# Routed expert tiles that finish their own rows: residual sum, layer norm and scatter to the output inside the tile loop

## The edit

`slots_y` and the gathers go. A new buffer `slots_s` holds, for each slot, x plus the shared expert's result and in a 257th column the number of the token. It is filled first with zeros and numbers over 2^20 (14 stores), then by seven indirect scatters of GpSimd behind those of `slots_x`. For each tile SyncE loads the 128 rows of `slots_s`; VectorE adds them to the down projection, copies the token numbers out as integers, takes mean and variance and, with the power from GpSimd, the normalised rows; GpSimd scatters these straight to the output by token number, leaving out numbers beyond the last token. All tiles but the last use one set of buffers (`fin[0]`, `ids[:, 0]`), the last one another.

```diff
@@ -63,7 +63,7 @@
 
         bank = [ctx.enter_context(nc.psum_tensor(f"bank{j}", [128, 512], F32)) for j in range(8)]
         slots_x = nc.dram_tensor("slots_x", (ROUTED_TILES * TILE, C), F32, kind="Internal").ap()
-        slots_y = nc.dram_tensor("slots_y", (ROUTED_TILES * TILE, C), F32, kind="Internal").ap()
+        slots_s = nc.dram_tensor("slots_s", (ROUTED_TILES * TILE, C + 1), F32, kind="Internal").ap()
 
 
         ident = sb("ident", [128, 128])
@@ -82,7 +82,8 @@
         xT = x2T
         ugs = sb("ugs", [128, KC, 2 * HID])
         dns = sb("dns", [128, HT, C])
-        zeros = sb("zeros", [128, C])
+        blank = sb("blank", [128, C + 1])
+        ids = sb("ids", [128, 2], U32)
 
 
         UG, DN = KC * 2 * HID, HT * C
@@ -169,13 +170,14 @@
         hr = mid[:, 0, 0:HID]
         hrT = spent[:, 2 * C:2 * C + HID].rearrange("p (k n) -> p k n", k=HT)
         gr = p2_all[:, 2 * C:2 * C + HID]
-        yr = p2_all[:, 0:C]
-        ysh = v2_all[:, 0:NT * C].rearrange("p (b n) -> p b n", b=NT)
-        ygat = xres
-        mv3 = used[:, 640:640 + 2 * NT].rearrange("p (b e) -> p b e", e=2)
-        st3 = used[:, 704:704 + 6 * NT].rearrange("p (b e) -> p b e", e=6)
-        ve3 = used[:, 816:816 + NT]
-        rs3 = used[:, 832:832 + NT]
+        zr = p2_all[:, 0:C]
+        shared_r = p2_all[:, 4 * C:5 * C + 1]
+        fin = [p2_all[:, j * C:(j + 1) * C] for j in (6, 7)]
+        ysh = v2_all[:, 0:NT * (C + 1)].rearrange("p (b n) -> p b n", b=NT)
+        mv3 = used[:, 640:642]
+        st3 = used[:, 704:710]
+        ve3 = used[:, 816:818]
+        rs3 = used[:, 832:834]
 
 
         pause = sem("pause")
@@ -215,11 +217,12 @@
         lgt_sb = sem("lgt_sb")
         s_logit, s_route, s_incl, s_eload = sem("s_logit"), sem("s_route"), sem("s_incl"), sem("s_eload")
         sh_gu, sh_g, sh_h, sh_y, sh_ysb = (sem(n) for n in ("sh_gu", "sh_g", "sh_h", "sh_y", "sh_ysb"))
-        scattered, gathered = sem("scattered"), sems("gathered", NT)
-        xs_loaded, ys_stored = sem("xs_loaded"), sem("ys_stored")
-        xst_pe, xst_sb, gu_pe, g_sb, h_sb, ht_pe, ht_sb, yr_pe, yr_sb = (
-            sem(n) for n in ("xst_pe", "xst_sb", "gu_pe", "g_sb", "h_sb", "ht_pe", "ht_sb", "yr_pe", "yr_sb"))
-        sum3, stats3, aggr3, ve3s, rstd3, done3, stored = sem("sum3"), sem("stats3"), sem("aggr3"), sem("ve3s"), sem("rstd3"), sem("done3"), sem("stored")
+        scattered, tokens, shared_out = sem("scattered"), sem("tokens"), sem("shared_out")
+        xs_loaded, shared_in = sem("xs_loaded"), sem("shared_in")
+        xst_pe, xst_sb, gu_pe, g_sb, h_sb, ht_pe, ht_sb, yr_pe = (
+            sem(n) for n in ("xst_pe", "xst_sb", "gu_pe", "g_sb", "h_sb", "ht_pe", "ht_sb", "yr_pe"))
+        sum3, ids_sb, stats3, aggr3, ve3s, rstd3, done3, stored = (
+            sem(n) for n in ("sum3", "ids_sb", "stats3", "aggr3", "ve3s", "rstd3", "done3", "stored"))
 
         PE_S1, PE_J1, PE_T1, PE_U1, PE_W1 = bank[0:2], bank[2:4], bank[4], bank[5:7], bank[7]
         PE_S2, PE_V2, PE_M2 = bank[0:STRIPS], bank[5], bank[6]
@@ -269,9 +272,9 @@
 
             sp.wait_ge(consts, 3)
             for t in range(ROUTED_TILES):
-                sp.dma_start(slots_x[t * TILE:(t + 1) * TILE, :], zeros[:]).then_inc(zeroed, 16)
-            for t in range(FEWEST_TILES, ROUTED_TILES):
-                sp.dma_start(slots_y[t * TILE:(t + 1) * TILE, :], zeros[:]).then_inc(zeroed, 16)
+                sp.dma_start(slots_x[t * TILE:(t + 1) * TILE, :], blank[:, 0:C]).then_inc(zeroed, 16)
+            for t in range(ROUTED_TILES):
+                sp.dma_start(slots_s[t * TILE:(t + 1) * TILE, :], blank[:]).then_inc(zeroed, 16)
             def load_ctx(b):
                 sp.wait_ge(v_pe, (b - 2) * KT + KT)
                 sp.dma_start(ctxT[:, b % 2], a["ctxT"][b]).then_inc(ctx_loaded[b % 2], 16)
@@ -287,34 +290,34 @@
             def load_tile(t):
                 sp.dma_start(xs, slots_x[bass.ds(t * TILE, TILE), :]).then_inc(xs_loaded, 16)
 
-            def store_tile(t):
-                sp.wait_ge(yr_sb, t + 1)
-                sp.dma_start(slots_y[bass.ds(t * TILE, TILE), :], yr).then_inc(ys_stored, 16)
+            def load_shared(t):
+                sp.dma_start(shared_r, slots_s[bass.ds(t * TILE, TILE), :]).then_inc(shared_in, 16)
 
             sp.wait_ge(scattered, 16 * NT)
             load_tile(0)
             sp.wait_ge(xst_pe, 1)
             load_tile(1)
+            sp.wait_ge(shared_out, 16 * NT)
+            load_shared(0)
             tiles = routed_tiles(sp)
             with sp.Fori(0, tiles - 2) as t:
                 sp.wait_ge(xst_pe, t + 2)
                 load_tile(t + 2)
-                store_tile(t)
-            store_tile(tiles - 2)
-            store_tile(tiles - 1)
-            flat = out.rearrange("b s c -> (b s) c").rearrange("(t p) c -> p t c", p=TILE)
-            parts = ((0, 4), (4, 6), (6, NT))
-            for start, end in parts:
-                sp.wait_ge(done3, end)
-                sp.dma_start(flat[:, start:end], ygat[:, start:end]).then_inc(stored, 16)
-            sp.wait_ge(stored, 16 * len(parts))
+                sp.wait_ge(ids_sb, t + 1)
+                load_shared(t + 1)
+            sp.wait_ge(ids_sb, tiles - 1)
+            load_shared(tiles - 1)
+            sp.wait_ge(stored, tiles * 16)
+            sp.sem_inc(pause, 1)
 
 
         @block.gpsimd
         def _(g):
             g.memset(ident[:], 0.0).then_inc(consts, 1)
             g.memset(minus_half[:], -0.5).then_inc(consts, 1)
-            g.memset(zeros[:], 0.0).then_inc(consts, 1)
+            g.memset(blank[:, 0:C], 0.0)
+            g.iota(blank[:, C:C + 1], pattern=[[0, 1]], base=1 << 20, channel_multiplier=1,
+                   allow_small_or_imprecise_dtypes=True).then_inc(consts, 1)
             g.wait_ge(consts, 3)
             g.affine_select(out=ident[:], in_=ident[:], compare_op=ALU.not_equal, fill=1.0, base=0,
                             pattern=[[-1, 128]], channel_multiplier=1).then_inc(consts, 1)
@@ -368,19 +371,36 @@
             g.affine_select(out=upto, in_=ones[:], compare_op=ALU.is_ge, fill=0.0, base=0,
                             pattern=[[1, 128]], channel_multiplier=-1).then_inc(consts, 1)
             g.wait_ge(s_route, ROUTE_SLOTS)
-            g.wait_ge(zeroed, 16 * (ROUTED_TILES + EXTRA_TILES))
+            g.wait_ge(zeroed, 16 * 2 * ROUTED_TILES)
             g.wait_ge(x2_done, NT)
             for b in range(NT):
                 g.indirect_dma_start(slots_x, bass.IndirectOffsetOnAxis(slot[:, b:b + 1], 0), xres[:, b], None).then_inc(scattered, 16)
-            g.wait_ge(ys_stored, routed_tiles(g) * 16)
-            g.sem_inc(pause, 1)
+            g.wait_ge(pv2, SLOTS)
+            g.iota(ysh[:, :, C:C + 1], pattern=[[TILE, NT]], base=0, channel_multiplier=1,
+                   allow_small_or_imprecise_dtypes=True).then_inc(tokens, 1)
+            g.wait_ge(tokens, 1)
             for b in range(NT):
-                g.indirect_dma_start(ygat[:, b], None, slots_y, bass.IndirectOffsetOnAxis(slot[:, b:b + 1], 0)).then_inc(gathered[b], 16)
-            for half in range(2):
-                g.wait_ge(ve3s, half + 1)
-                cut = slice(4 * half, min(4 * half + 4, NT))
-                g.tensor_tensor(rs3[:, cut], ve3[:, cut], minus_half[:].to_broadcast([128, cut.stop - cut.start]), ALU.pow).then_inc(rstd3, 1)
-
+                g.wait_ge(sh_ysb, b + 1)
+                g.indirect_dma_start(slots_s, bass.IndirectOffsetOnAxis(slot[:, b:b + 1], 0), ysh[:, b], None).then_inc(shared_out, 16)
+
+            flat = out.rearrange("b s c -> (b s) c")
+            tiles = routed_tiles(g)
+
+            def root3(t, p):
+                g.wait_ge(ve3s, t + 1)
+                g.tensor_tensor(rs3[:, p:p + 1], ve3[:, p:p + 1], minus_half[:], ALU.pow).then_inc(rstd3, 1)
+
+            def to_out(t, p):
+                g.wait_ge(done3, t + 1)
+                g.sem_inc(pause, 1)
+                g.indirect_dma_start(flat, bass.IndirectOffsetOnAxis(ids[:, p:p + 1], 0), fin[p], None,
+                                     bounds_check=T - 1, oob_is_err=False).then_inc(stored, 16)
+
+            with g.Fori(0, tiles - 1) as t:
+                root3(t, 0)
+                to_out(t, 0)
+            root3(tiles - 1, 1)
+            to_out(tiles - 1, 1)
 
 
         @block.tensor
@@ -844,7 +864,7 @@
                 if first:
                     pe.wait_ge(sh_ysb, NT)
                 else:
-                    pe.wait_ge(yr_sb, t)
+                    pe.wait_ge(sum3, t)
                 for m in range(HT):
                     mm = pe.matmul(YB[:, 0:C], hrT[:, m, :], arena[:, bass.ds(e[m], C)], start=(m == 0), stop=(m == HT - 1))
                 mm.then_inc(yr_pe, 1)
@@ -1344,7 +1364,7 @@
 
             def shared_sum(b):
                 v.wait_ge(sh_y, b + 1)
-                v.tensor_tensor(ysh[:, b], bank[6 + b % 2][:, 0:C], xres[:, b], ALU.add).then_inc(sh_ysb, 1)
```

(54 more changed lines are left out.)

## The computation

```python
logits = x_ @ router.T
idx = jnp.argmax(logits, axis=-1)
onehot = jax.nn.one_hot(idx, router.shape[0], dtype=x.dtype)
u = jnp.einsum('bc,ehc->ebh', x_, up)
g = jnp.einsum('bc,ehc->ebh', x_, gate)
h = jax.nn.silu(g) * u
ye = jnp.einsum('ebh,ech->ebc', h, down)
y = jnp.einsum('ebc,be->bc', ye, onehot)
ys = jax.nn.silu(x_ @ w_gate_s.T) * (x_ @ w_up_s.T) @ w_down_s.T
...
x = _layernorm(x + (y + ys).reshape(b, t, c), axis=-1)
```

## The kernel as it stood

| what | value |
|---|---|
| median of the timed runs | 462.08 us (461.56 to 464.71) |
| profiled execution, its own time | 461.74 us |
| its span | 460.0 us |
| mean granted TensorE clock | 0.981 |
| busy: TensorE, VectorE, ScalarE, GpSimd | 416.0, 242.0, 194.8, 37.8 us |
| last down projection's copy starts (L1375) | 439.24 us |
| first gather starts (L378) | 442.41 us |

### Profiler output for the unedited kernel

One profiled execution on the slowest core, in us unless ns is written; L12 is line 12 of the kernel. 1 busy time (PEld: TensorE's weight loads), 2 busy tenths in 40 slices (PEclk: granted clock), 3 DMA queues, 4 the chain that ended last, 5 costly groups with the idle time before them and its releaser, 6 DMA issues.

```text
span 460.0 us, 8866 instructions
## 1 busy us (share of the span) xinstructions
PE 416.0 (90%) x3119; PEld 294.9 (64%) x3120; DVE 242.0 (53%) x709; ACT 194.8 (42%) x580; POOL 37.8 (8%) x59
## 2 busy tenths in 40 slices
PE   5998999999999988999999999999899999999910
PEld 5865878778786766676666666766654656555510
DVE  1366666656656637575666565757724622222225
ACT  1063353433534528676666656676741010111200
POOL 3010010110101001000010100101000320000043
PEclk9999999999999999999999999999999999999975
DMA  7993000000000102124040406500000120111123
GB/s 257 359 389 107 1 1 1 0 2 1 1 1 1 34 21 119 66 105 167 8 170 3 171 2 216 232 1 1 2 1 0 36 70 11 36 35 46 34 68 114
DMA packets 16137, 33.29 MB, mean 72 GB/s; under 512 B 2096, under 2 KB 10784, under 8 KB 14816
## 3 DMA queue, kind: packets, MB, share of 16 engines
q1 hardware_dynamic: 15152, 30.68, 18.4%
q0 software_dynamic: 672, 1.84, 1.3%
q10 hardware_dynamic: 272, 0.23, 0.2%
HBM read 26.97 MB, written 5.77 MB: 71 GB/s over the span
## 4 chain that ended last, share of the span: by engine, by line
PE 78%; DVE 9%; issue 4%; DMA 3%; POOL 3%; ACT 2%; DVEq 0%; POOLq 0%; SPq 0%; ACTq 0%
PE bank L603 11%; PE bank L405 9%; PE bank L419 6%; PE bank L585 6%; PE bank L475 6%; PE bank L503 5%; PE bank L497 4%; PE bank L825 4%; PE bank L849 3%; PE bank L831 3%; PE bank L462 3%; PE bank L619 3%; PE bank L759 3%; PE bank L436 3%; PE bank L448 2%
## 5 line engine op out<-in xcount | busy, mean ns | idle before, releaser
L1199 DVE CUSTOM_DVE_ANT_0 p<-bank,mask 112x375 f32<-112x375 f32 x128 | 62.8, 546 | 33.7 <-PE bank L585 33.7
L965 ACT ACTIVATE p<-p,nm 112x375 f32<-112x375 f32 x128 | 74.7, 608 | 6.7 <-DVE nm L1199 6.7
L603 PEld LDWEIGHTS bank<-ident,p 112*125 112x125 f32 x384 | 48.9, 187 | 22.5 <-issue 18.0
L972 ACT ACTIVATE pT<-bank 125x336 f32<-125x336 f32 x96 | 42.8, 447 | 47.5 <-PE bank L603 47.5
L603 PE MATMUL bank<-ident,p 112*125 112x112 f32 x384 | 59.6, 287 | 1.3
L405 PE MATMUL bank<-x2T,arena 128*128 128x224 f32 x256 | 54.7, 362 | 5.2 <-DMA arena<-in_wqkv 5.2
L908 ACT ACTIVATE p<-bank,nm 112x112 f32<-112x112 f32 x128 | 43.6, 366 | 18.6 <-DVE nm L1073 18.6
L405 PEld LDWEIGHTS bank<-x2T,arena 128*128 128x128 f32 x256 | 47.9, 196 | 5.2 <-DMA x2T<-in_xT 4.8
L1066 DVE TENSOR_SCALAR arena<-bank 128x448 f32<-128x448 f32 x32 | 20.0, 624 | 28.7 <-PE bank L405 28.6
L585 PE MATMUL bank<-kT,qz 32*112 32x375 f32 x256 | 28.8, 517 | 4.3 <-DVE pT L1207 2.4
L339 POOL TENSOR_TENSOR rstd<-veps,minus_half 128x1 f32<-128x1 f32 x14 | 7.7, 550 | 303.5 <-DVE veps L1099 303.5
(11 more groups left out here) (135 smaller groups left out, 574.9 us busy)
## 6 DMA issues: line engine op xcount, KB each, us to landing
arena<-in_ug SPq DMA_DIRECT2D x8, 1024.0 KB, 6.1
arena<-in_dn SPq DMA_DIRECT2D x8, 512.0 KB, 7.0
mid<-in_ctxT SPq DMA_DIRECT2D x8, 375.0 KB, 3.3
arena<-in_wqkv SPq DMA_DIRECT2D x8, 256.0 KB, 5.1
slots_x<-zeros SPq DMA_DIRECT2D x14, 128.0 KB, 7.2
kT<-slots_x SPq DMA_DIRECT2D x9, 128.0 KB, 2.0
slots_y<-p SPq DMA_DIRECT2D x9, 128.0 KB, 1.7
arena<-in_wqkv SPq DMA_DIRECT2D x2, 512.0 KB, 6.3
```

Source lines behind the costliest of these rows:

```text
L603: mm = pe.transpose(PE_T2[r][0:SK, t * S:(t + 1) * S], p2[i % RING][:, t * SK:(t + 1) * SK], ident[0:S, 0:S])
L965: act.activation(p2[i % RING], p2[i % RING], ACT.Exp, bias=nm2[:, i % H:i % H + 1], scale=-1.0).then_inc(exp2, 1)
L972: act.activation(pT2[0:SK, i % RING], PE_T2[r][0:SK, 0:KT * S].rearrange("p (k n) -> p k n", k=KT), ACT.Copy).then_inc(pt2_act, 1)
L1199: v.tensor_tensor_reduce(p2[i % RING], PE_S2[r][0:S, 0:S2], bias[:], 1.0, 3e38, ALU.add, ALU.min, accum_out=nm2[:, i % H:i % H + 1]).then_ ...
```

## On the chip

New time over old: 0.9763, so faster.

The changed kernel takes 452.35 us (median of 4 runs, 450.34 to 453.58) against 461.85 us, a ratio of 0.9763 with a 95% interval of 0.9728 to 0.9799: 9.5 us faster by the medians. 448.6 us had been forecast, with 445.8 to 453.5 as the range.

A forecast was written before the change was run, and what follows sets the result against it. The prediction took TensorE to set the pace where the change acts, about 5.9 us per expert tile, with a tail free of TensorE work behind it. Sum: 462.1 - 15 + 1.5 = 448.6 us, range 445.8 to 453.5.

The forecast's parts named there:

- The price of the last tile: End of the kernel: the end lies 5.5 to 6.1 us behind the last down projection instead of 20.8.
- The sum with its norm: Last tile on VectorE: sum and norm 2.49 us, with the copy of the ids 2.6 us.
- GpSimd's start of the scatter: Last tile: GpSimd takes 0.3 to 0.9 us to start the scatter to the output.
- The scatter: Last tile: an indirect scatter lands 2.40 us after its start.
- the end behind the landing: Kernel's end, after the last scatter has landed: 0.2 us.
- the whole end: From the last down projection to the kernel's end: about 15 us less than the 20.8 us before.
- The tile loop: Added waits and shared DMA engines around the tiles' loads: 1.5 us given back together.
- The scatters of the shared expert beside the first load of rows: Ahead of the tile loop: these scatters share the DMA engines with that load, costing up to 0.5 us.
- The wait for the seventh of them ahead of the third load: SyncE waits for the shared expert's seventh scatter before its third load: 0 to 1 us.
- SyncE issues the next tile's rows only behind the copy of the ids: Tile loop: each next load of rows comes 0.1 to 0.2 us later, about 1 us over the tiles.
- the ring of one set of buffers: Tile loop: next ids wait for this tile's scatter, 2.6 + 0.6 + 2.4 = 5.6 us, just under 5.9.
- its way to a slower kernel: Tile loop: scatters needing about 5.7 us make the ring 8.3 us, kernel about 467 us; chance of slower 0.02.

## Review

### Why the prediction held in its direction and range, and missed by 3.8 us

**The main cause of the gain is the end of the kernel, which no longer makes a round trip through DRAM.** Before, 20.76 us passed from the copy of the last down projection (439.24) to the end of the span (460.0): a store, a wait, seven gathers issued one behind the other, sums, norms, the output's store. After, it is 6.95 us (444.65 to 451.6), 13.8 us less. With the tile's sums and norms left in the loop, but the rows stored in slot order and gathered at the end, the kernel took 463.74 us, a ratio of 1.0021 to the kernel before, and its end was 21.06 us long (GpSimd stored the rows there and the output left in one store, where SyncE stored rows and three parts before). So it is the scatter in place of store, gathers and output store that pays; the norms had to move into the loop so that it could be done there. Moved alone they bring nothing at the end: what they save behind the gathers (2.8 us) the last tile's norm costs ahead of its store (3.0 us).

**The price of the last tile was put at 5.5 to 6.1 us and is 6.95.** The sum with its norm was forecast at 2.6 us and took 2.53 (444.65 to 447.18). GpSimd's start of the scatter was forecast at 0.3 to 0.9 and took 0.89 (447.18 to 448.07). The scatter was forecast at 2.4 us to landing, which is the median of the nine that the trace shows (2.1 to 4.0). The term that was too small is the end behind the landing, put at 0.2 us; SyncE's last wait is 0.2 us in the kernel before, but 1.1 us here. That is 1.2 us of the 3.8: 15 us had been forecast for the whole end, and it gave 13.8. The Trainium skill, DMA: Bandwidth & Descriptors, "Anatomy of one DMA — SWDGE (gpsimd) path", gives 2.0 us plus the bytes at 436 GB/s for a DMA that GpSimd issues; for 128 KB that makes an estimate of 2.3 us, and the trace's median of 2.4 agrees, but not its longest of 4.0.

**The tile loop was forecast to give back 1.5 us and gave back 2.47, because one scatter came late.** From the first scatter of rows to the last sum it took 78.53 us instead of 76.06, and 77.73 in a second profile of the same kernel, 1.67 more than before. The three terms of the forecast held in size. The scatters of the shared expert beside the first load of rows, put at up to 0.5 us, cost 0.2 (12.5 us from the first scatter to TensorE's first turn of rows instead of 12.3). The wait for the seventh of them ahead of the third load, put at 0 to 1 us, cost 0.3 (5.28 us from the second turn to the third instead of 4.95, and 4.96 with that wait moved to ScalarE's queue). That SyncE issues the next tile's rows only behind the copy of the ids, put at about 1 us, cost 1.1 us in the second profile of the changed kernel and 0.8 in the kernel that gathers its rows back and has no scatters to the output. The first profile has 1.9 there: a scatter that started at 407.58 landed 3.96 us later, the next ids waited 0.91 us for it, the next rows were loaded that much later, and that turn of TensorE took 7.0 us instead of 5.9 to 6.3.

**The step of the prediction that failed here is the ring of one set of buffers.** It was put at 5.6 us a turn, 2.4 of them the scatter, just under the 5.9 of a tile, and so at no cost. With a median landing of 2.4 us it held in most turns. But the scatters landed in anything from 2.1 to 4.0 us, and in the three profiles that had one of 3.7 to 4.0 us, with this order of loads, the tile stage took 48.6 to 48.9 us from the third turn of rows to the last sum, against 47.95 in the one with none above 3.3 and 47.7 in the one without such scatters. The prediction had this path as its way to a slower kernel, with all eight turns late; in the profile one was late enough to be waited for.

**In the loop a late scatter costs time through the queue of loads.** With the loads of x plus shared expert issued by ScalarE instead, SyncE's loads of rows stand behind no ids. The stage then took 75.56 us, less than in the kernel before, each turn after the third 5.82 us instead of 5.9 to 6.5 (and 7.0 once), and the kernel 447.92 us against 451.81. The ids waited for the scatter in five turns there, 1.4 us in all, and no turn grew. That the stage became shorter than before the change fits a wait that the kernel before had already: its weight loads waited 4.4 us in all for rows, whose load stood behind the store of the tile. Behind the last tile no load follows, but the end does, and there the ring shows directly: with the set shared by all tiles the ids waited 1.86 us for the scatter before, and the end took 8.89 us instead of 7.02.

**The remaining part comes mostly from an early stretch that varies from run to run.** The profiled execution of the changed kernel reached its first scatter of rows 2.94 us later than that of the kernel before, which the prediction left at no change. Its first 64 projection matmuls ended 1.05 us later (20.32 against 19.27), and it had a granted clock of 0.66 from 45 to 50 us, where the kernel before had 1.00, the full 2.4 GHz; TensorE was busy for 2.95 us of the five from 40 to 45 in both. In the seven profiles the three with a clock of 0.66 to 0.71 there took 345.8 us from the end of those matmuls to the first scatter, the three with 1.00 and the change in them took 344.1 to 344.2, and the kernel before 343.9: the low clock cost 1.6 us. Two kernels with the same early part as the changed one, one with the loads moved to ScalarE and one with a single set of buffers, had 1.00 and came to the scatter at 363.37 and 363.46. The kernel before itself has this spread: of its 11 runs on one chip six took 461.5 to 462.6 us and five 464.2 to 464.9. The low clock came in those three profiles whose first 64 matmuls ended last (19.98 us or later, against 19.32 or earlier); whether the one leads to the other is not shown. With the fill of the new buffer moved to a quiet time the kernel took 450.33 us against 451.81, with overlapping intervals, and one of its six runs took 452.77 us all the same. So a part of the fill in this remains possible, 2.9 us of it does not.

Together: 462.1 - 13.8 for the end + 1.7 to 2.5 for the loop gives 450.0 to 450.8 us, about what the fastest runs show (450.34 and 450.57), and the longer early stretch of some runs puts the medians 1.2 to 2 us above them.

### What to carry to other kernels

When a kernel ends with a permutation of rows, look whether each tile can finish its own rows and write them straight to their place: the price is then one tile's chain behind the last matmul instead of a store, a wait and as many gathers as there are blocks. What moves into the loop must fit into idle time of its engine, and above all must not stand ahead of a load in the same queue: two loads with different conditions in one in-order queue hold each other up, and here giving them two queues was worth 2.2 us of the tile loop in the profiles (77.73 to 75.56 us) and 3.9 us by the medians, which also hold the early stretch. The Trainium skill, Perfetto Trace Analysis, "DMA Optimizations", advises giving loops one DMA-capable engine for inputs and another for outputs. The changed kernel does that, with its loads on SyncE and its stores on GpSimd; in these runs that was not enough, as the two inputs, on one queue, had to be parted as well. A ring of buffers that is sized by the median of a transfer stalls on the late ones: here one scatter of 4.0 us instead of 2.4 cost about 0.8 us of the tile stage. The last turn of the ring is worth buffers of its own (1.9 us in the profiles). Whether two sets in turn for all tiles would take away the rest was not run.

### What the runs showed that was not expected

- Scatters of 128 rows of 1 KB, the same instruction in the same loop, landed 2.1 to 4.0 us after their start (median 2.4 or 2.5), and the slowest one took 3.3 to 4.0 us in each of the five profiles that have them.
- GpSimd started an indirect DMA 0.87 to 0.91 us behind the event that it waited for (449.66 to 450.53 for the gathers, 447.18 to 448.07 and 406.67 to 407.58 for the scatters to the output), and 0.30 us behind another one that it need not wait for. The wait as such is not the reason: three scatters of the shared expert waited for VectorE's sum as well and started 0.3 us behind its end, the first at 386.33 behind 386.05:

```profile
385.63 0.42 DVE L1367 TENSOR_TENSOR v<-bank,xres 128x256 f32<-128x256 f32 x1 [2.60 <-PE bank L790]
...
386.33 0.96 POOL L384 DMA_INDIRECT slots_s<-v,slot  x1 [6.20 <-DVE v L1367]
```

  In the program those with 0.87 to 0.91 us have a count that is known only at run time in their wait, and an increment of a semaphore (`pause`) between the wait and the DMA. Which difference it is was not tested.
- SyncE's last wait, behind the last DMA's landing, was 1.1 us where the kernel ended with GpSimd's scatter, and 0.2 us where it ended with SyncE's own store. The first kind of kernel also has a wait with a run-time count and a semaphore increment at SyncE's end; the cause was not looked for.
- A granted clock of 0.66 to 0.71 from 45 to 50 us came in some executions and not in others, though TensorE had been busy for 2.94 or 2.95 us of the five before it in two of the three with it and in all four without; it cost 1.6 us.
